# Two edits to a layered attention kernel: rotated partners by DMA instead of by a second product, and a position table that stands once per head with zeros

## The chip, the cores and the metric

The kernel runs on one core of one Trainium2 chip. The metric is the device time of one execution in microseconds (us), the median of several runs. A core has TensorE (PE; its weight loads are shown as PEld), VectorE (DVE), ScalarE (ACT), GpSimd (POOL) and SyncE (SP). In this kernel SP only issues DMAs. TensorE's granted clock is shown as a share of 2.4 GHz: 1.00 is 2.4 GHz, 0.50 is 1.2 GHz.

## The reference, cut to what matters

The input `x` is 8 sequences of 512 tokens of 128 features, float32. Each sequence goes through four layers:

```python
# layer A: attention with relative positions, 16 heads of 8
content = einsum('bihd,bjhd->bhij', q + u_bias, k)
pos     = relative_shift(einsum('bihd,jhd->bhij', q + v_bias, p))   # p = sinusoids @ Wp
x = softmax((content + pos) * scale) @ v, projected
# layer B: one-head attention of 128, then 8 experts of 512, weighted by a softmax gate
# layer C: causal attention, 16 heads of 64, with rotary positions on q and k
x1, x2 = x[..., 0::2], x[..., 1::2]
rot = stack([x1 * cos - x2 * sin, x1 * sin + x2 * cos], -1)
# layer D: a norm and one routed expert of 512
```

Two places matter here. In layer A, `pos` multiplies each query with a table of positions `p`, head by head. In layer C every feature of q and k is rotated with its partner, the feature beside it.

## The kernel before, in words

**Layout.** Activations lie features by tokens, 128 partitions by 512 columns, for one sequence at a time (the loop over `b`, 0 to 7). All engines run their own instruction lists, written out by hand in the order in which they are to run; semaphores hold them together. PSUM has 8 banks of 512 float32 columns.

**Position products (`a_pos`, L504 to L526).** Layer A of sequence b+1 needs, per head, a strip of 128 by 2560 scores of queries against positions. It is made in 5 units of one bank (512 columns) each, 80 units per sequence. A unit has two to four products, of 128, 256 or 384 columns. The stationary operand is a slice of `qv`, the moving one a slice of `pz`, both float16. Four heads lie stacked in the four groups of 32 partitions, so a product of one head uses 32 rows of the array: `qv[q, g, ...]`, `pz[q, g, ...]` with `q = quadrant(h)`. ACT or DVE then copies the bank out (`a_ext_act` L534, `a_ext_dve` L542) to one of four strips in SBUF, and SP writes a full strip to DRAM (`a_write`, L547 and L548), 1280 KB each. It is read back with a skewed access pattern, which does the shift.

**When they run.** For sequence 0 all 80 units run in a stage of their own (the lead), right after a stage that loads and splits the weights. For sequences 1 to 7 the units are spread over the layers A, B, C of the sequence before. They stand there as `fill(name)` calls, 42 names in all, between the other products: "norm" has 12 units, "m0a" to "m7b" one or two each between the experts' products, "r0" to "r9" one each at the start of layer C. Two banks take turns in each part (`RING_T`, `RING_M`). Of sequence 7 no fill is made.

**Projections of layer C (`c_w`, L1497 to L1502).** Rounds r = 0 to 15 make q (even r) or k (odd r) of two heads at once, 128 features. Weights and activations are held as float16 pairs (high and low part), so each product is three matmuls (`three`, L1474 to L1478). The partner's value comes from a second product with a table of the same weights whose neighbouring columns are swapped (`c_wqs`, `c_wks`). A round has two halves f of 256 tokens; each half fills bank 4 with the value (256 columns) and the partner's value (256 columns): 6 matmuls of 256 columns, 12 per round.

**After them.** DVE multiplies a full bank by cosine and sine (`c_turn`, L1128 to L1140, once per half), POOL adds the two parts (`c_sum`, L732), ACT rounds to the high part (`c_round`, L865), POOL makes the low part (`c_low`, L741). `ta` holds two rounds, `a32` two, `chi` and `clo` six.

**The order in layer C.** A step s_ of the loops at L969 (ACT), L1279 (DVE), L1706 (PE) and L761 (POOL) does the score of head s_+2, the projection of round s_+6, the softmax scaling of head s_, the transposes of head s_-1 (`c_transpose` L1552), and the products with v. The loops start at s_ = -6. On PE a step is: score (L1514), half 0 of the round, half of `c_v`, transposes 0 and 1, fill and down products, half 1 of the round, fill, `c_v`, transpose 2, two blocks of values (L1566), transpose 3, and in odd steps the output projection (L1577). From step -4 to -1 `c_v` makes v. For b > 0, DVE also finishes layer D of the sequence before in steps -4 and -3 (L654 to L686). The reciprocal at L1158 (`c_inverse`) marks the start of step s_ on DVE for s_ = 0 to 15.

```python
for s_ in range(-6, CH + 4):                  # PE, L1706
    ...
    c_score(s_ + 2)
    c_w(r, 0)                                 # r = s_ + 6
    c_transpose(t, 0); c_transpose(t, 1)      # t = s_ - 1
    fill(...); routed_down(...)
    c_w(r, 1)
    ...
```

## Time and profile before

| | |
|---|---|
| median of 3 runs | 2696.09 us (2694.83 to 2698.64) |
| the profiled execution, its own time | 2699.8 us |
| its span, first to last instruction | 2697.8 us |
| PE busy | 87% of the span, 16808 matmuls |
| PE weight loads busy | 52% |
| DVE, ACT, POOL busy | 67%, 65%, 27% |
| mean granted TensorE clock | 0.921 |
| DMA | 319.99 MB |

Durations below are of the profiled execution. Busy time of PE is drawn longer than the work, since a matmul's end overlaps the next one's start: where the rate matters, the distance from one start to the next is read. The execution consists of a load stage (to about 37 us), first products and norms (to 68), the lead (68 to 140), and eight sequences of about 321 us each.

### The profile page before, as it was taken

How to read it: one execution, taken by the hardware profiler on the slowest of the kernel's cores; microseconds unless marked ns; L12 is line 12 of the kernel's file. 1: busy time of each engine (PE TensorE's matmuls, PEld its weight loads, DVE VectorE, ACT ScalarE, POOL GpSimd, SP SyncE). 2: the span in 40 equal slices, each digit the busy share in tenths (PEclk: the TensorE clock that was granted, in tenths of full speed). 3: DMA queues.
4: the chain of work that ended last, by engine and by line, in shares of the span. 5: the costliest groups of instructions: out<-in, count | busy, mean ns of one | idle time of the engine just before them, and what ended most of it. 6: DMA issues, size and time to landing. Idle time of an engine off the chain costs nothing.

```text
span 2697.8 us, 46691 instructions
## 1 busy us (share of the span) xinstructions
PE 2337.9 (87%) x16808; PEld 1407.7 (52%) x16808; DVE 1799.1 (67%) x4851; ACT 1761.8 (65%) x3535; POOL 723.6 (27%) x731
## 2 busy tenths in 40 slices
PE   2578899889988899899898898988998889988897
PEld 1244555456554556545555465545655455554654
DVE  3476667856867568666677667685686756865484
ACT  3376657856777557776577666785667755775764
POOL 2000253003620136102450035400362013600362
PEclk9588989989989899989999899998999989999999
DMA  4763312533133421442205322153313342142000
GB/s 164 324 212 146 134 63 79 176 137 137 44 129 126 176 123 51 147 154 118 122 32 192 147 119 83 68 186 137 137 44 129 126 176 118 47 150 78 1 5 5
DMA packets 101046, 319.99 MB, mean 119 GB/s; under 512 B 6984, under 2 KB 16848, under 8 KB 84176
## 3 DMA queue, kind: packets, MB, share of 16 engines
q1 hardware_dynamic: 100816, 317.01, 31.3%
q8 instruction: 134, 2.20, 0.3%
q14 instruction: 96, 0.79, 0.1%
HBM read 147.12 MB, written 169.87 MB: 117 GB/s over the span
## 4 chain that ended last, share of the span: by engine, by line
PE 60%; ACT 16%; DVE 12%; issue 7%; POOL 0%; DVEq 0%; ACTq 0%
PE ps L1476 6%; PE ps L1391 6%; PE ps L1566 5%; PE ps L1478 5%; PE ps L1477 5%; PE ps L1514 5%; PE ps L1552 4%; PE ps L1404 4%; ACT v L800 3%; DVE ps L1036 3%; PE ps L519 2%; PE ps L524 2%; PE ps L474 2%; ACT pt L953 2%; PE ps L1577 2%
## 5 line engine op out<-in xcount | busy, mean ns | idle before, releaser
L800 ACT ACTIVATE v<-ps,mx 128x512 f32<-128x512 f32 x416 | 277.5, 691 | 93.4 <-DVE mx L1036 91.8
L1391 PE MATMUL ps<-k_ident,v 128*128 128x128 f32 x1664 | 252.7, 299 | 39.7 <-ACT v L800 14.8
L757 POOL TENSOR_TENSOR pt<-pt 128x512 f16<-128x512 f32 x128 | 150.3, 1175 | 489.5 <-ACT pt L953 489.2
L1391 PEld LDWEIGHTS ps<-k_ident,v 128*128 128x128 f32 x1664 | 200.6, 152 | 154.0 <-ACT v L800 57.5
L872 ACT ACTIVATE pt<-pt,mn 128x128 f32<-128x128 f32 (+3 forms) x512 | 279.6, 550 | 0.0
L1149 DVE CUSTOM_DVE_ANT_0 pt<-ps,k_mask_s 128x128 f32<-128x128 f32 (+3 forms) x512 | 236.6, 484 | 46.7 <-PE ps L1514 37.7
L1036 DVE CUSTOM_DVE_ANT_0 ps<-ps,work 128x512 f32<-128x512 f32 x352 | 235.2, 713 | 39.1 <-PE ps L1377 39.1
L1552 PE MATMUL ps<-k_ident,pt 128*128 128x128 f32 x1280 | 215.3, 284 | 30.9 <-ACT ext L886 30.8
L736 POOL TENSOR_TENSOR work<-work 128x512 f32<-128x512 f32 x128 | 162.9, 1273 | 263.0 <-DVE work L1139 182.3
L730 POOL TENSOR_SCALAR pt<-pt,inv 128x128 f32<-128x128 f32 (+1 forms) x256 | 199.0, 790 | 120.0 <-DVE inv L1158 119.4
L950 ACT ACTIVATE pt<-ps,k_m_b 128x512 f16<-128x512 f32 x256 | 177.0, 691 | 76.9 <-PE ps L1478 76.9
L519 PE MATMUL ps<-pz,qv 32*128 32x128 f16 (+2 forms) x768 | 193.3, 289 | 34.3 <-DVE ext L542 10.2
L524 PE MATMUL ps<-pz,qv 32*128 32x128 f16 (+2 forms) x768 | 195.7, 289 | 25.1 <-DVE v L542 10.3
L1171 DVE COPY ext<-ps 128x384 f32<-128x384 f32 (+2 forms) x384 | 154.6, 416 | 91.1 <-PE ps L1552 90.9
L1552 PEld LDWEIGHTS ps<-k_ident,pt 128*128 128x128 f32 x1280 | 147.9, 142 | 110.0 <-ACT ext L886 44.2
L1110 DVE TENSOR_TENSOR pt<-pt 128x512 f16<-128x512 f32 x128 | 95.1, 743 | 146.0 <-ACT pt L953 146.0
L1514 PE MATMUL ps<-pt 64*128 64x512 f16 (+3 forms) x1536 | 177.9, 300 | 10.6 <-issue 7.2
L1476 PE MATMUL ps<-s_m_w,pt 128*128 128x128 f16 x1024 | 182.6, 224 | 1.5 <-issue 1.0
L1477 PE MATMUL ps<-s_m_w,pt 128*128 128x128 f16 x1024 | 181.9, 224 | 0.0
L1478 PE MATMUL ps<-s_m_w,pt 128*128 128x128 f16 x1024 | 181.6, 223 | 0.0
L808 ACT ACTIVATE pt<-ps 128x512 f32<-128x512 f32 x272 | 152.7, 601 | 42.6 <-PE ps L1391 41.9
L953 ACT ACTIVATE pt<-ps,k_m_b 128x512 f32<-128x512 f32 x256 | 177.9, 695 | 0.0
(230 smaller groups left out, 5598.7 us busy)
## 6 DMA issues: line engine op xcount, KB each, us to landing
...
spill<-ext SPq DMA_DIRECT2D x64, 1280.0 KB, 4.5
spill<-v SPq DMA_DIRECT2D x32, 1280.0 KB, 4.5
spill<-work SPq DMA_DIRECT2D x32, 1280.0 KB, 4.4
...
xin<-in_x SPq DMA_DIRECT2D x8, 256.0 KB, 2.8
out<-xo SPq DMA_DIRECT2D x8, 256.0 KB, 4.9
```

What stands on the lines that cost most here:

```text
L519: last = pe.matmul(dst[:, lo - w * S:hi - w * S], qv[q, g, blk(i)], pz[q, g, m:m + hi - lo], start=True, stop=True)
L524: last = pe.matmul(dst[:, lo - w * S:hi - w * S], qv[q, g, i * P + 1:(i + 1) * P + 1], pz[q, g, m:m + hi - lo], start=True, stop=True)
L800: act.activation(score_rows(h)[:, i, :], bank((i + 2) % 4), ACT.Exp, bias=mx[:, h % 2, i, 0:1], scale=-1.0).then_inc(sem["a_exp_act"], 1)
L872: act.activation(p_, p_, ACT.Exp, bias=mn[:, h % 4, i:i + 1], scale=-1.0, accum_out=total[:, h % 4, i:i + 1]).then_inc(sem["c_exp_act"], 1)
L1036: dve.tensor_tensor_reduce(bank((i + 2) % 4), bank((i + 2) % 4), shifted[h % HELD][:, i, :], -A_SCALE, FAR, ALU.add, ALU.min, mx[:, h % 2, ...
L1149: dve.tensor_tensor_reduce(prob[:, h % 4, ROWS[i]:ROWS[i] + w], ps[:, at, c0:c0 + w], k["mask_s"][:, (NB - 1 - i) * P:(NB - 1 - i) * P + w ...
L1391: last = pe.transpose(bank(4 + j % 2)[:, blk(i)], score_rows(h)[:, i, blk(j)], ident[:])
L1476: pe.matmul(dst, a[0], b_[0], start=begin, stop=True, skip_group_check=True)
L1477: pe.matmul(dst, a[0], b_[1], start=False, stop=True, skip_group_check=True)
L1478: return pe.matmul(dst, a[1], b_[0], start=False, stop=True, skip_group_check=True)
L1514: last = pe.matmul(ps[:, at, c0:c0 + w], a[rows, q, blk(i)], b_[rows, kk, 0:w], start=t == 0, stop=True, skip_group_check=True)
L1552: last = pe.transpose(bank(bank_of(h, j))[:, blk(i - j)], prob[:, h % 4, ROWS[i] + j * P:ROWS[i] + (j + 1) * P], ident[:])
```

## The change

It makes two edits.

**Partners by transfer.** The swapped tables and their products go. `c_w(r)` is one product of three matmuls of 512 columns, into bank 4. DVE multiplies the same bank twice, first by the (signed) sine, then by the cosine. When the first is done, SP issues two DMAs (`c_swap`), which copy even partitions to odd ones and odd to even ones, of 64 partitions by 2 KB each, into `twin`. POOL adds `twin` to the cosine part. PE and DVE start their loops a step earlier (-7) and run a round ahead (r = s_+7); POOL and ACT keep theirs. On PE the fills and down products of a step now stand after the transposes and values, and the order of c_v, transposes and values shifts. The strips of heads 14 and 15 are written after the swaps of rounds 3 and 5 in SP's list, and the store of the output stands after all 16 swaps.

**The table once per head.** `pz` grows from 4 to 16 tables (one per head). Each holds the head's 32 rows and zeros elsewhere. `qv` stays stacked. So the position products run over all 128 rows. The table is made compactly as before, and four DMAs spread it; PE waits for them before the lead.

```diff
-SPLIT = ("c_wq", "c_wqs", "c_wk", "c_wks", "c_wv", "m_w1", "m_w2")
+WRITTEN = {3: 14, 5: 15}
+SPLIT = ("c_wq", "c_wk", "c_wv", "m_w1", "m_w2")
...
-        pz = sb("pz", [P, G, S + 4], F16)
+        pz = sb("pz", [P, AH_, S + 4], F16)
...
+        twin = work[:, S:3 * S].rearrange("p (a s) -> p a s", s=S)
-        ta = work[:, 5 * S:9 * S].rearrange("p (r f t s) -> p r f t s", r=2, f=2, t=2)
+        ta = work[:, 5 * S:9 * S].rearrange("p (r t s) -> p r t s", r=2, t=2)
...
+                sp.wait_ge(setup_pool, 2)
+                sp.wait_ge(setup_dve, len(SPLIT) - 1 + 5 + G)
+                for q in range(HG):
+                    sp.dma_start(pz[32 * q:32 * q + 32, q:AH_:HG, 1:S + 1], compact[32 * q:32 * q + 32, :, :]
+                                 ).then_inc(positions_spread, 16)
...
-                    last = pe.matmul(dst[:, lo - w * S:hi - w * S], qv[q, g, blk(i)], pz[q, g, m:m + hi - lo],
+                    last = pe.matmul(dst[:, lo - w * S:hi - w * S], qv[:, g, blk(i)], pz[:, h, m:m + hi - lo],
                                      start=True, stop=True)
...
+        def c_swap(sp, b, r):
+
+            if r >= 2:
+                sp.wait_ge(*after(b, "c_sum_pool", r - 2))
+            sp.wait_ge(*after(b, "c_turn_dve", 2 * r))
+            for odd in range(2):
+                sp.dma_start(twin[odd:P:2, r % 2, :], ta[1 - odd:P:2, r % 2, 0, :]).then_inc(swapped[r % 2], 16)
...
                     if b + 1 < B:
-                        for h in range(AH_):
+                        for h in range(AH_ - 2):
                             a_write(sp, b, h, LETTERS)
+                    for r in range(CH):
+                        c_swap(sp, b, r)
+                        if r in WRITTEN and b + 1 < B:
+                            a_write(sp, b, WRITTEN[r], LETTERS)
...
                 def c_sum(r):
                     pool.wait_ge(*after(b, "c_turn_dve", 2 * r + 1))
+                    pool.wait_ge(swapped[r % 2], 32 * (CH // 2 * b + r // 2 + 1))
...
+                    pool.tensor_tensor(a32[:, r % 2, :], ta[:, r % 2, 1, :], twin[:, r % 2, :], ALU.add).then_inc(sem["c_sum_pool"], 1)
...
-                def c_turn(r, f):
+                def c_turn(r, t):
...
-                    dve.wait_ge(*after(b, "c_w_pe", 2 * r + f))
+                    dve.wait_ge(*after(b, "c_w_pe", r))
...
-                    for s_ in range(-6, CH + 1):
-                        r, h, t = s_ + 6, s_ + 2, s_ - 1
+                    for s_ in range(-7, CH + 1):
+                        r, h, t = s_ + 7, s_ + 2, s_ - 1
...
-                def c_w(r, f):
-
-                    if r or f:
-                        pe.wait_ge(*after(b, "c_turn_dve", 2 * r + f - 1))
-                    for t, w in enumerate((("c_wq", "c_wqs"), ("c_wk", "c_wks"))[r % 2]):
-                        last = three(bank(4)[:, half_of(t)], half_pair(w, blk(r // 2)), (xh[:, half_of(f)], xl[:, half_of(f)]))
+                def c_w(r):
+
+                    if r:
+                        pe.wait_ge(*after(b, "c_turn_dve", 2 * r - 1))
+                    last = three(bank(4), half_pair(("c_wq", "c_wk")[r % 2], blk(r // 2)), (xh, xl))
                     last.then_inc(sem["c_w_pe"], 1)
...
-                    for s_ in range(-6, CH + 4):
-                        r, t = s_ + 6, s_ - 1
+                    for s_ in range(-7, CH + 4):
+                        r, t = s_ + 7, s_ - 1
...
                         if 0 <= t < CH:
                             c_transpose(t, 0)
+                        if 0 <= t < CH:
                             c_transpose(t, 1)
+                        if -5 < s_ < 0:
+                            c_v(2 * s_ + 9)
+                        if 0 <= c < NC_:
+                            c_values(c, u)
+                        if 0 <= c < NC_:
+                            c_values(c, u + 1)
+                        if 0 <= t < CH:
+                            c_transpose(t, 2)
+                        if 0 <= t < CH:
+                            c_transpose(t, 3)
                         if 2 * r < RAMP:
-                            fill("r%d" % (2 * r))
-                        if b and 2 * r in DOWN:
-                            routed_down(pe, b - 1, DOWN.index(2 * r))
-                        if r < CH:
-                            c_w(r, 1)
+                            fill("r%d" % (2 * r + 0))
+                        if b and 2 * r + 0 in DOWN:
+                            routed_down(pe, b - 1, DOWN.index(2 * r + 0))
...
```

Left out of the print: the staging of the two swapped tables, which goes with them; `compact`, a view of the buffer `v` that holds the table before it is spread; `gt`, which now lies in `ot`; and the table `c_turn`, which has the same size with sine and cosine as two rows of 512.

## Rows read from the trace of the kernel before

**Rows 1.** The page, part 4: the chain that ended last, by engine

```profile
PE 60%; ACT 16%; DVE 12%; issue 7%; POOL 0%; DVEq 0%; ACTq 0%
```

**Rows 2.** Windows of sequence 1: busy of PE, PEld, DVE, ACT, POOL, clock, DMA, GB/s

```profile
556.60:570.30 13.70, 12.42 (x48) 5.71 (x49) 6.83 (x20) 8.09 (x15) 1.27 (x2) 0.50 0.78 324
...
603.40:648.80 45.40, 42.61 (x465) 28.78 (x465) 33.56 (x78) 31.60 (x54) 18.13 (x16) 1.00 0.28 117
...
665.60:694.50 28.90, 27.14 (x189) 16.28 (x188) 18.51 (x44) 13.24 (x27) 13.19 (x11) 0.94 0.31 124
694.50:708.00 13.50, 10.73 (x92) 7.30 (x92) 13.32 (x44) 11.41 (x33) 11.33 (x13) 1.00 0.00 0
708.00:747.00 39.00, 38.85 (x305) 25.00 (x304) 34.00 (x105) 29.81 (x80) 27.17 (x29) 1.00 0.01 2
```

**Rows 3.** Timeline of PE, an odd step of layer C (start, duration, line, count)

```profile
729.42 1.30 PE L1514 MATMUL ps<-pt 64*128 64x384 f16 x12
...
731.32 0.93 PE L1552 MATMUL ps<-k_ident,pt 128*128 128x128 f32 x7
732.27 0.28 PE L1476 MATMUL ps<-qhi,s_c_wk 128*128 128x256 f16 x1
...
732.93 0.38 PE L1552 MATMUL ps<-k_ident,pt 128*128 128x128 f32 x2
...
736.06 1.31 PE L1514 MATMUL ps<-pt 64*128 64x384 f16 x12
```

**Rows 4.** Timeline of DVE: the reciprocals that open steps 0, 3, 10, 15

```profile
694.54 0.18 DVE L1158 RECIPROCAL inv<-total 128x4 f32<-128x4 f32 x1 [0.50 <-ACT pt L872]
...
707.84 0.17 DVE L1158 RECIPROCAL inv<-total 128x4 f32<-128x4 f32 x1
...
747.11 0.16 DVE L1158 RECIPROCAL inv<-total 128x4 f32<-128x4 f32 x1
...
771.34 0.18 DVE L1158 RECIPROCAL inv<-total 128x4 f32<-128x4 f32 x1 [0.94 <-ACT pt L872]
```

**Rows 5.** Timeline of PE: a position unit between two of the experts' products

```profile
610.13 0.38 PE L1478 MATMUL ps<-qhi,s_m_w 128*128 128x512 f16 x1
610.44 0.28 PE L524 MATMUL ps<-pz,qv 32*128 32x256 f16 x1
...
610.84 0.21 PE L519 MATMUL ps<-pz,qv 32*128 32x128 f16 x1
610.99 0.23 PE L1476 MATMUL ps<-s_m_w,pt 128*128 128x128 f16 x1
611.05 0.22 PE L1477 MATMUL ps<-s_m_w,pt 128*128 128x128 f16 x1
```

**Rows 6.** Timeline, start of layer C: turns on DVE, sum and low part on POOL

```profile
665.61 0.69 DVE L1139 SCALAR_TENSOR_TENSOR work<-ps,k_c_turn 128x512 f32<-128x512 f32 x1 [1.70 <-PE ps L1478]
...
677.28 0.69 DVE L1139 SCALAR_TENSOR_TENSOR work<-ps,k_c_turn 128x512 f32<-128x512 f32 x1 [1.04 <-PE ps L1478]
...
670.12 1.27 POOL L736 TENSOR_TENSOR work<-work 128x512 f32<-128x512 f32 x1 [12.45 <-DVE work L1139]
672.13 1.16 POOL L741 TENSOR_TENSOR pt<-work,pt 128x512 f16<-128x512 f32 x1 [0.74 <-ACT pt L865]
```

**Rows 7.** Timeline of PE around the "norm" fill, clock 0.50

```profile
556.43 1.95 PE L1340 MATMUL ps<-k_a_wo,work 128*128 128x128 f32 x8
...
567.66 2.07 PE L1618 MATMUL ps<-xt,k_b_wq 128*128 128x512 f32 x2
```

**Rows 8.** Windows of the load stage and of the lead, columns as in rows 2

```profile
0.00:37.00 37.00, 0.09 (x1) 0.09 (x1) 10.19 (x6) 13.36 (x8) 13.06 (x11) 1.00 0.85 299
...
68.50:125.00 56.50, 39.57 (x185) 16.26 (x185) 27.52 (x41) 22.69 (x38) 0.00 (x0) 0.50 0.83 345
```

**Rows 9.** DMA issues: count, KB each, median us from issue to landing

```profile
spill<-ext SPq DMA_DIRECT2D x64, 1280.0 KB, 4.5
...
xin<-in_x SPq DMA_DIRECT2D x8, 256.0 KB, 2.8
```

49 lines of the change are left out of this document (17 added, 32 removed).

## The prediction, made before the changed kernel ran

> **What bounds the kernel now.** The chain of waits comes first: PE holds 60% of it [rows 1], so work taken from PE can count, but only where nothing stands behind it. Then I cut one sequence (number 1; sequences 2 to 6 repeat it within 0.1 us in the marks that I read) into windows [rows 2] and ask which engine is full. There are four kinds of stretch. In the experts' stretch PE is busy 42.61 of 45.40 us and ACT 31.60: PE sets the pace. In layer C from step 3 to 9 PE is busy 38.85 of 39.00, DVE 34.00: PE again, with DVE not far behind. In steps 0 to 2 DVE is busy 13.32 of 13.50: work taken from PE is worth nothing there. In the ramp of layer C (first turn to step 0, 28.90 us) nobody is full for a simple reason: PE is drawn busy 27.14, but at a clock of 0.94 and in a chain product, turn, product. The window at 556.60 is different again: the clock is at its lower level, 1.2 GHz, for all 13.70 us.
>
> The clock needs a second look. In the lead PE is busy 39.57 of 56.50 us and the clock stays at 0.50 throughout [rows 8]; that stage has nothing but products of 32 rows. The "norm" fill, 12 such units, lies in the low window of sequence 1. The experts' products, 128 rows, hold 1.00. So rows suggest that 32-row products leave the clock low. They don't show what the clock does when the fills have 128 rows.
>
> **Part 1, half of the projection products.** Before, a round has 12 products of 256 columns; in a steady odd step the second six start at 732.27 and end where transpose 2 starts, 732.93 [rows 3]: 0.66 us. The change leaves three of 512 columns, as long as one such group. So 0.66 us of PE goes per round. The wait before the second group goes too: the seven transposes started at 731.32 and need 7 x 0.107 = 0.75 us, to 732.07, the group began at 732.27, so 0.20 us was a wait for the first turn. Together 0.86 us of the 6.64 us between scores (729.42 to 736.06).
>
> *Steps 3 to 9.* They take 747.11 - 707.84 = 39.27 us, 5.61 each [rows 4]. Two floors stand below. Steps 10 to 14 have neither turn nor projection and still take (771.34 - 747.11) / 5 = 4.85 us: a chain through softmax, transposes and copies. Steps 0 to 2, held by DVE, take (707.84 - 694.54) / 3 = 4.43 us. PE alone would give 5.61 - 0.86 = 4.75. Since the floor of 4.85 is found without turns, and DVE is busy 34.00 of 39.00, I take 5.1 for six steps, a gain of 0.5 each, 3.0. Step 9 loses its round entirely (rounds now run a step ahead) and should fall to about 4.9, a gain of 0.7. Sum 3.7 us per sequence; bounds 1.5 (5.4 per step) and 5.3 (4.85 per step).
>
> *The ramp.* It gets a seventh round. Before: first turn 665.61, end of the second turn of round 2 at 677.28 + 0.61 = 677.9, then 16.6 us to the reciprocal at 694.54 [rows 4, 6], in which DVE is nearly full with layer D's end, v copies, minima and three rounds' turns. That tail stays the same 16.6, with rounds 4 to 6 in place of 3 to 5. So the question is when round 3's turns end. New chain from the first turn: sine turn 0.65, transfer L, sum 1.27, rounding on ACT plus handover 0.74 (the idle before the low part), low part 1.16 [rows 6], second sum 1.27, then the turns of round 3, which wait for the sum of round 1, 1.3. L is in no row. Nearest: `xin`, 256 KB in one DMA, 2.8 us from issue to landing; a strip of 1280 KB takes 4.5 [rows 9]. A swap is 256 KB in two DMAs, so I take 2.8; as bounds 1.5 (about half of `xin`) and 7.3 (behind a strip on the same queue, 2.8 + 4.5, as the strips of heads 14 and 15 do to rounds 4 and 6). Sum 0.65 + 2.8 + 1.27 + 0.74 + 1.16 + 1.27 + 1.3 = 9.2; before, 12.3. PE can hold this back: round 1's product now stands behind two fills and two down products, which at the lower clock add some 2 us. I take 11 for 12.3 before, plus 1.2 of first product and norm stretch with the clock up: a gain of 2.5 us per sequence, bounds -2 and 4.6, for sequences 0 to 6. Sequence 7 has no fills, its ramp is already short: nothing.
>
> The Trainium skill ("DMA: Bandwidth & Descriptors", two cost components) puts a fixed 2.0 us on a DMA plus bytes over 436 GB/s. By that, with 128 KB, a swap would be 2.3 us, and the ramp 0.5 us shorter than my sum.
>
> In the steady steps the transfer is covered: rounds run one step (over 4.4 us) ahead of POOL, which scales 1.5 us and makes a low part before it sums. Cover gone, each round would cost up to L.
>
> **Part 2, 128 rows.** *Changes of shape.* In the experts' stretch 512 columns take 0.213 us, but the position product begins 0.31 after the last one (610.13 to 610.44); 128 columns take 0.053, but the experts' product begins 0.15 after the last position product (610.84 to 610.99) [rows 5]. 0.097 us is lost each time, 0.19 per fill; 15 fills lie in the stretch, 2.85 us. With one shape it should go; PE is full 94% of the time and some fills wait for a copy: 2.3 us, bounds 0 and 2.8. Elsewhere (13 fills of layer B) PE mostly waits anyway: 0.5.
>
> The skill ("TensorEngine Tiling (Array Packing)", key properties) says that a change of tiling mode drains TensorE; the 0.097 us agrees.
>
> *The clock.* Around the "norm" fill eight projection products take 1.95 us and the first two of layer B 2.07 [rows 7], at 1.2 GHz. At twice the clock they would take about half. Twelve units of ACT copies lie between, and ACT is busy 8.09 of the 13.70 us, so at most 5.6 us can go. I take the eight products whole (1.0) and the rest at even odds (0.8): 1.8, bounds 0 and 5.6.
>
> *Weights.* Every 128-row product reloads 128 columns of weights, as the experts' products do; those start 0.06 us apart for 128 columns (610.99, 611.05), so the load is hidden. The skill ("TensorE: Matmul & The Clock Gate", part 3) says that a weight load overlaps running matmuls only when the row group differs, which speaks against the change: by that each product would bare its load. It is a rival below.
>
> *Lead and load stage.* The lead moves 345 GB/s at a DMA share of 0.83 and its copies leave gaps; I take 0, bound -5. Two tables of 512 KB are not loaded: at 299 GB/s [rows 8] 3.5 us, less since issuing also holds the stage: -2.5. The larger memset of `pz` lies on POOL, which has 23.94 of 37 us free there; the four spreading DMAs (some 5 us) land before PE gets to the lead, behind norms and transposes to 68.
>
> **The sum.** 8 x 3.7 (steady) + 7 x 2.5 (ramp) + 7 x 2.3 (experts) + 7 x 2.3 (layer B) + 2.5 = 81.8 us. Against the profiled execution: 2699.8 - 81.8 = 2618. It lies 3.7 us above the median, so the median becomes 2696.1 - 81.8 = 2614.
>
> **The rivals.**
> *A, only part pays (0.22).* DVE takes over layer C (it is busy 87% already, and the ramp has one round of turns more, 1.3 us), and the clock falls anyway. Left: 8 x 1.5 + 7 x 2.3 + 7 x 0.5 + 2.5 = 34; time 2662. For it: the floors of rows 4. Against: PE full in both stretches.
> *B, the transfer becomes the loop: slower (0.06).* `ta` and `twin` hold two rounds, so turn, transfer, sum, turn of round r+2 closes a ring: (0.65 + L + 1.27 + 0.2) / 2 per round. In steady steps it decides from L = 2 x 5.1 - 2.1 = 8.1 us, in the ramp (4.1 per round) from about 6. If the 64-partition pieces took L = 11, a round would cost 6.6: the ramp of seven rounds 46 us for 29, +17, the other nine rounds 1.0 more each than before, +9; less 2.8 of part 2, +23 per sequence, some 185 in all: 2881. Against: 2.8 us for 256 KB.
> *C, weight loads are bared: slower (0.03).* 1536 position products, some 0.1 us each, 154 us: 2614 + 154 = 2768. Against: rows 5.
> *D, more than I take (0.09).* Steady steps at 4.85 and the clock up through layer B: 2614 - 8 x 1.6 - 7 x 3.5 = 2577.
> *E, the clock shows nothing of 128 rows (inside the forecast):* 7 x 1.8 = 13 less gain, 2627.
>
> **How the numbers follow.** Forecast 0.60. The range reaches from D (2577) to just beyond A (2662): 2575 to 2668. Faster by over 0.2% (5.4 us, about what a measurement of this kernel can tell from no change): forecast, A, D, 0.90; within 0.2%: 0.02, from the low end of A; slower 0.08, B and C.
>
> **What would show it.** Right: the second projection group gone; reciprocals of steps 3 to 9 about 5.1 us apart; the ramp near 26 us; products follow position products without the 0.1 us; DVE's sequence of rounds ahead of POOL by a step, swaps landing 2 to 3 us after issue; the low window at the "norm" fill cut. Wrong: sums on POOL that wait for a swap in every round (B), distances of 0.15 us and more between 128-column position products (C), or steps still above 5.4 us with DVE full (A).

## The result and the profile after

The changed kernel takes 2570.18 us (median of 4 runs, 2567.21 to 2577.5) where the kernel before takes 2697.36 in the same call: ratio 0.9533, 95% interval [0.951, 0.9555]. That is 127 us, against 82 forecast, and below the low end of the range (2575).

The page of the changed kernel: span, busy times, granted clock, chain by engine, two groups and the swaps' DMA line.

```profile
span 2569.0 us, 44770 instructions
...
PE 2160.6 (84%) x15656; PEld 1294.9 (50%) x15656; DVE 1775.4 (69%) x4849; ACT 1743.8 (68%) x3533; POOL 730.0 (28%) x731
...
PEclk8589989999999999999998999999999999989998
...
PE 49%; ACT 19%; DVE 15%; issue 9%; POOL 1%; DMA 1%; SPq 0%; DVEq 0%; ACTq 0%; POOLq 0%
...
L527 PE MATMUL ps<-pz,qv 128*128 128x128 f16 (+2 forms) x768 | 187.3, 272 | 50.7 <-ACT ext L542 16.3
...
L758 POOL TENSOR_TENSOR work<-work 128x512 f32<-128x512 f32 x128 | 169.9, 1327 | 91.7 <-DMA work<-work 55.7
...
work<-work SPq DMA_DIRECT2D x256, 128.0 KB, 2.0
```

PE's share of the chain fell from 60% [rows 1] to 49%; ACT, DVE and "issue" took what PE gave up. The 256 DMAs of the swaps (two per round) land 2.0 us after their issue in the median.

Windows of the changed kernel, sequence 1, columns as in rows 2: output projection of layer A to the first product of layer B (the "norm" stretch), on to the first up product, the experts, the ramp, steps 0 to 2, steps 3 to 9, steps 10 to 14, and the lead.

```profile
536.84:545.37 8.53, 6.59 (x45) 3.44 (x46) 6.09 (x19) 7.62 (x14) 1.26 (x2) 1.00 0.93 385
545.37:569.08 23.71, 19.52 (x134) 14.28 (x134) 15.70 (x29) 10.70 (x22) 0.00 (x0) 1.00 0.60 249
578.03:623.82 45.79, 43.53 (x513) 32.86 (x514) 33.03 (x78) 33.44 (x56) 18.07 (x16) 1.00 0.34 140
635.25:658.80 23.55, 21.59 (x142) 11.31 (x140) 17.45 (x46) 12.63 (x27) 13.28 (x11) 1.00 0.58 229
658.80:674.59 15.79, 10.14 (x61) 5.76 (x62) 14.95 (x42) 11.38 (x32) 11.81 (x12) 0.87 0.15 55
674.59:711.80 37.21, 34.55 (x242) 19.80 (x240) 33.34 (x104) 29.21 (x80) 27.70 (x28) 0.97 0.14 51
711.80:734.76 22.96, 21.91 (x163) 13.50 (x162) 14.70 (x54) 18.64 (x54) 9.06 (x11) 1.00 0.26 92
...
68.50:125.00 56.50, 37.57 (x175) 15.63 (x173) 25.60 (x37) 21.49 (x36) 0.00 (x0) 0.51 0.87 359
```

Windows of the kernel before at the same marks, for the three stages whose boundaries differ from [rows 2], and for steps 10 to 14. Ramp and steps 0 to 9 stand in rows 2 (between the reciprocals themselves steps 0 to 2 take 13.3 us, steps 3 to 9 39.3).

```profile
556.40:567.70 11.30, 9.99 (x46) 4.75 (x46) 5.90 (x19) 7.76 (x14) 1.27 (x2) 0.51 0.83 346
567.70:593.60 25.90, 21.70 (x133) 14.06 (x134) 16.17 (x29) 10.67 (x22) 0.00 (x0) 0.95 0.49 204
603.40:653.20 49.80, 47.01 (x514) 33.12 (x513) 34.02 (x78) 33.48 (x56) 18.13 (x16) 0.97 0.32 133
...
747.10:771.30 24.20, 22.30 (x160) 13.08 (x160) 15.64 (x54) 18.78 (x53) 9.90 (x12) 1.00 0.25 88
```

Cutting all eight sequences at such marks gives the whole difference. The columns "table" and "transfer" are two of the experiments below, each against the kernel before; "table" holds the 128-row table alone, "transfer" all the rest of the change. All in us, sums over the sequences:

| stage | forecast | change | table alone | transfer alone |
|---|---|---|---|---|
| load stage and lead | -2.5 | -4.0 | -0.3 | -2.3 |
| layer B, to the first down product | -16.1 (with the stretch to the first turn) | -41.5 | -40.4 | -1.8 |
| experts | -16.1 | -25.7 | -25.5 | -1.8 |
| experts' end to the first turn | (above) | -6.0 | -6.6 | -0.3 |
| ramp of layer C | -17.5 | -31.9 | -19.1 | -11.1 |
| steps 0 to 2 | 0 | +18.1 | -1.6 | +19.2 |
| steps 3 to 9 | -29.6 | -22.5 | 0 | -25.5 |
| steps 10 to 14 | 0 | -10.1 | 0 | -10.1 |
| rest of layer C, to the next layer B | 0 | -5.4 | +5.4 | -5.3 |
| sum | -81.8 | -128.8 (spans) | -87.9 | -38.8 |

The parts add up: -87.9 - 38.8 = -126.7 for -128.8 together. Each column comes from one profiled execution. By the medians of the runs the table alone is worth 95 us and the transfer alone 37: the four runs of the table alone lie between 2596 and 2612 us, and the profiled one is the slowest of them. Two rows have scatter of their own size: the stretch of load stage and lead reads 236.6 to 239.4 us in the kernel before and the three variants that differ from it in layer C alone, and 231.9 to 236.2 in such variants of the change; the rest of layer C reads 758 to 764 us in runs of the change whose code there is the same. So two things need a cause: why the table is worth 88 us and more where some 32 were taken, and what happens in steps 0 to 14 of layer C, where three rows of the table differ from the forecast, one of them with the other sign. One reading of the clock goes with the first: the records show 427.7 us at 1.2 GHz in the span before and 273.9 after.

### The profile page after: what moved, and what is told of

The parts are those of the page before. It is cut to its first block, busy times and chain, and to the rows that moved or that the text cites. A ratio compares the mean times of both kernels' runs of the same rounds, so it can differ in the third digit from the quotient of the medians.

```text
span 2569.0 us, 44770 instructions
## 1 busy us (share of the span) xinstructions
PE 2160.6 (84%) x15656; PEld 1294.9 (50%) x15656; DVE 1775.4 (69%) x4849; ACT 1743.8 (68%) x3533; POOL 730.0 (28%) x731
## 3 DMA queue, kind: packets, MB, share of 16 engines
q1 hardware_dynamic: 121584, 350.06, 36.4%
## 4 chain that ended last, share of the span: by engine, by line
PE 49%; ACT 19%; DVE 15%; issue 9%; POOL 1%; DMA 1%; SPq 0%; DVEq 0%; ACTq 0%; POOLq 0%
PE ps L1411 6%; PE ps L1585 5%; PE ps L1496 4%; PE ps L1424 4%; PE ps L1498 4%; PE ps L1497 4%; PE ps L1533 3%; ACT v L821 3%; DVE ps L1057 3%; ACT pt L893 3%; PE ps L1571 2%; PE ps L482 2%; DVE pt L1169 2%; PE ps L1596 2%; DVE ext L1191 2%
## 5 line engine op out<-in xcount | busy, mean ns | idle before, releaser
L1411 PE MATMUL ps<-k_ident,v 128*128 128x128 f32 x1664 | 245.8, 294 | 40.4 <-ACT v L821 15.3
L1411 PEld LDWEIGHTS ps<-k_ident,v 128*128 128x128 f32 x1664 | 194.9, 149 | 151.5 <-ACT v L821 56.6
L1057 DVE CUSTOM_DVE_ANT_0 ps<-ps,work 128x512 f32<-128x512 f32 x352 | 235.1, 713 | 31.9 <-PE ps L1397 31.9
L1169 DVE CUSTOM_DVE_ANT_0 pt<-ps,k_mask_s 128x128 f32<-128x128 f32 (+3 forms) x512 | 231.3, 481 | 31.8 <-PE ps L1533 28.8
L1571 PE MATMUL ps<-k_ident,pt 128*128 128x128 f32 x1280 | 210.9, 295 | 23.2 <-DVE ext L1191 16.2
L527 PE MATMUL ps<-pz,qv 128*128 128x128 f16 (+2 forms) x768 | 187.3, 272 | 50.7 <-ACT ext L542 16.3
L532 PE MATMUL ps<-pz,qv 128*128 128x128 f16 (+2 forms) x768 | 187.9, 271 | 32.3 <-DVE v L550 11.1
L1533 PE MATMUL ps<-pt 64*128 64x512 f16 (+3 forms) x1536 | 189.0, 307 | 30.3 <-POOL pt L762 26.3
L1571 PEld LDWEIGHTS ps<-k_ident,pt 128*128 128x128 f32 x1280 | 152.7, 148 | 119.8 <-issue 72.2
L1191 DVE COPY ext<-ps 128x384 f32<-128x384 f32 (+2 forms) x384 | 148.8, 414 | 88.3 <-PE ps L1571 88.0
L1585 PE MATMUL ps<-ext,v 128*64 128x512 f32 (+3 forms) x1024 | 176.6, 467 | 38.5 <-ACT work L913 37.8
L758 POOL TENSOR_TENSOR work<-work 128x512 f32<-128x512 f32 x128 | 169.9, 1327 | 91.7 <-DMA work<-work 55.7
L1131 DVE TENSOR_TENSOR pt<-pt 128x512 f16<-128x512 f32 x128 | 89.0, 696 | 131.8 <-ACT pt L974 131.8
L1496 PE MATMUL ps<-s_m_w,pt 128*128 128x128 f16 x1024 | 174.8, 219 | 2.0 <-issue 1.0
## 6 DMA issues: line engine op xcount, KB each, us to landing
work<-work SPq DMA_DIRECT2D x256, 128.0 KB, 2.0
```

The source lines that it names most:

```text
L532: last = pe.matmul(dst[:, lo - w * S:hi - w * S], qv[:, g, i * P + 1:(i + 1) * P + 1], pz[:, h, m:m + hi - lo], start=True, stop=True)
L1057: dve.tensor_tensor_reduce(bank((i + 2) % 4), bank((i + 2) % 4), shifted[h % HELD][:, i, :], -A_SCALE, FAR, ALU.add, ALU.min, mx[:, h % 2, ...
L1169: dve.tensor_tensor_reduce(prob[:, h % 4, ROWS[i]:ROWS[i] + w], ps[:, at, c0:c0 + w], k["mask_s"][:, (NB - 1 - i) * P:(NB - 1 - i) * P + w ...
L1191: dve.tensor_copy(probt[:, h % 4, COLS[j]:COLS[j] + S - j * P], bank(bank_of(h, j))[:, 0:S - j * P]).then_inc(sem["c_pt_dve"], 1)
L1411: last = pe.transpose(bank(4 + j % 2)[:, blk(i)], score_rows(h)[:, i, blk(j)], ident[:])
L1496: pe.matmul(dst, a[0], b_[0], start=begin, stop=True, skip_group_check=True)
```

## The experiments

### The table alone, and the transfer alone

**e1_rows32**: the changed kernel with its position products back on 32 rows.

```diff
-  pe.matmul(..., qv[:, g, blk(i)], pz[:, h, m:m + hi - lo], ...)
+  q = slice(32 * (h % HG), 32 * (h % HG) + 32)
+  pe.matmul(..., qv[q, g, blk(i)], pz[q, h, m:m + hi - lo], ...)
```

> The changed kernel with its position products back on the 32 rows of the head (the tables are the same): the transfer of partners alone. Theory as measured so far (the 128 rows bring more than the 4.6 us per sequence that were forecast, through the clock and the lost shape changes in five stretches): slower than the changed kernel by 7 x 9 to 11, 63 to 80 us, so 2633 to 2650 us; experts' stretch (first to last down product) back from 45.8 to about 49.8 us, attention output to up products back from 32.2 to about 37. Rival (the transfer brings most and the rows only the forecast 4.6): slower by 32 us, near 2602, experts' stretch 48.

Measured: 2662.87 us (2660.61 to 2669.28), ratio 0.987 [0.9852, 0.9887]. That is slower than either forecast: going back to 32 rows costs 92.7 us, more than the theory had.

**e2_zeros**: the kernel before with the table of 128 rows. The swapped weight tables made room for it, and the plain ones stand in their place: the partner's value is left out of the rotation, every product is still issued, and two tables fewer are loaded.

```diff
-  pz = sb("pz", [P, G, S + 4], F16)
+  pz = sb("pz", [P, AH_, S + 4], F16)
-  qv[q, g, blk(i)], pz[q, g, m:m + hi - lo]
+  qv[:, g, blk(i)], pz[:, h, m:m + hi - lo]
-  (("c_wq", "c_wqs"), ("c_wk", "c_wks"))[r % 2]
+  (("c_wq", "c_wq"), ("c_wk", "c_wk"))[r % 2]
```

> The kernel before with 128-row position products alone. Projections still take twelve products of 256 columns per round; the two swapped weight tables are left out (the plain tables stand in their place) to make room, so the partner values are not the rotated ones. Theory: 2697 less 7 x 10 and 3 for the load stage: 2620 to 2635; steps 0 to 3 of layer C stay 13.3 us, steps 10 to 15 stay 24.2. Rival (rows bring 4.6 per sequence): 2660.

Measured: 2604.68 us (2596.45 to 2611.83), ratio 0.9649 [0.962, 0.9679], below both forecasts. Windows of its sequence 1, the same stages:

```profile
540.69:549.21 8.52, 6.59 (x45) 3.44 (x45) 6.08 (x19) 7.61 (x14) 1.27 (x2) 1.00 0.93 386
549.21:572.92 23.71, 19.52 (x133) 14.27 (x134) 15.70 (x29) 10.71 (x22) 0.00 (x0) 1.00 0.60 250
581.88:627.69 45.81, 43.55 (x512) 32.85 (x513) 33.04 (x78) 33.48 (x56) 18.09 (x16) 1.00 0.34 140
```

These are the changed kernel's windows to 0.03 us. Nearly everything from the output projection of layer A to the first turn comes from the table (72.5 us over the sequences, where the transfer alone gives 3.9).

### Rows, clock and shape

**e3_rows64** and **e4_experts32** change the number of rows: 64 rows everywhere, and 32 rows in the fills between the experts' products ("m0a" to "m7b") alone.

```diff
 # e3_rows64
+  q = slice(64 * (h % HG // 2), 64 * (h % HG // 2) + 64)
 # e4_experts32
+  q = slice(32 * (h % HG), 32 * (h % HG) + 32) if name and name[0] == 'm' else slice(0, P)
```

> The changed kernel with position products on the 64 rows that hold the head's 32 and 32 of zeros. The change of array shape stays, the rows double. If the gain is the shape change alone, this equals the 32-row run, and the lead stays at clock 0.50. If rows raise the clock, part of the gain in layer B comes back (the low window at the norm fill shorter than 13.7 us) while the experts' stretch, already at 1.00, stays at its 32-row time but for its last 3.4 us.

> The changed kernel with 32 rows in the fills of the experts' stretch only. Theory: that stretch has 15 fills, each 0.19 us for two shape changes, and one low window of 3.4 us at its end: 2.3 + 1.7 = 4.0 us per sequence, 28 us in all, 2598. Rival (shape only): 2.3 per sequence, 16 us, 2586.

Measured: e3_rows64 2639.98 us (2634.62 to 2647.18), ratio 0.9783 [0.9758, 0.9807]. e4_experts32 2593.95 us (2589.57 to 2598.9), ratio 0.9609 [0.9587, 0.963].

**e9_layerb32**: 32 rows in the fills from "tail" to "wo", that is around and in layer B, alone.

```diff
+  q = slice(32 * (h % HG), 32 * (h % HG) + 32) if name in LAYER_B_FILLS else slice(0, P)
```

> The changed kernel with the position products back on 32 rows in the fills between a sequence's output projection of layer A and the end of layer B alone; experts, ramp, layer C and the lead keep 128 rows. Rows theory (32-row products leave the clock at 1.2 GHz where they fill PE's waits, and their excess is paid where they fill): wo to bq 11.3 us again (8.5 in the changed kernel), bq to up 25.9 (23.7), up to the first down product 9.4 to 9.9, experts 45.8 to 48 with the clock's inheritance; 7 x 5.0 to 6.5 = 35 to 46 us, 2605 to 2616. Rival (layer B waits for other engines, so only the shape change of 0.1 us a fill is paid): 7 x 0.5 = 4 us, about 2574.

Measured: 2612.55 us (2610.63 to 2626.12), ratio 0.9693 [0.9667, 0.9719]: the rows theory's range, not the rival's 2574. The experts' window of e4_experts32, and the two of layer B with the experts' of e9_layerb32 behind them:

```profile
582.68:630.85 48.17, 45.37 (x514) 31.54 (x513) 34.04 (x78) 33.48 (x56) 18.13 (x16) 1.00 0.32 134
```

```profile
544.97:556.24 11.27, 9.99 (x45) 4.75 (x46) 5.83 (x19) 7.72 (x14) 1.27 (x2) 0.51 0.82 343
556.24:582.22 25.98, 21.77 (x134) 14.19 (x135) 16.21 (x29) 10.67 (x22) 0.00 (x0) 0.95 0.50 205
591.98:637.79 45.81, 43.55 (x512) 32.83 (x513) 33.03 (x78) 33.48 (x56) 18.09 (x16) 1.00 0.34 140
```

e4_experts32 takes the experts' term apart. With 32 rows and the clock at 1.00 in the whole stretch it is 48.17 us; with 128 rows 45.79: 2.38 us for changes of shape, where 2.3 was forecast. The kernel before took 49.80 at a mean clock of 0.97: the other 1.6 us are clock. This low clock is not carried over from layer B. In the kernel before, sequence 1 has 1.00 from 597.6 to 648.6 us, and the clock falls only at the end of the stretch:

```profile
648.60:652.20 3.60, 3.60 (x34) 3.54 (x34) 0.67 (x2) 1.88 (x2) 0.00 (x0) 0.53 0.88 360
```

With 32 rows in the experts' fills alone this window comes back in only one of sequences 1 to 6 (49.76 us; the others 48.17), so the run lies at 2594 us, between the theory's 2598 and the rival's 2586. With 32 rows everywhere (e1_rows32) it comes back in four of the six. What decides between them is not shown.

e9_layerb32 gives back the low clock of layer B with one edit (11.27 us at 0.51 for 8.53 at 1.00), 40.7 us over the sequences, and leaves the experts as they were. So 32-row products in a stretch whose other work is the same leave the clock at 1.2 GHz, and 128-row products leave it at 2.4. 64 rows do not help much:

```profile
540.26:549.65 9.39, 7.42 (x45) 3.58 (x45) 5.83 (x19) 7.82 (x14) 1.27 (x2) 0.87 0.93 385
549.65:576.67 27.02, 23.04 (x133) 15.00 (x134) 16.21 (x29) 10.75 (x22) 0.00 (x0) 0.92 0.50 207
```

The first window is nearer to 128 rows, the second longer than with 32 in e9_layerb32 (25.98), and the whole kernel keeps 70 us of the 93 that 32 rows cost. The changes of shape cost as much with 64 rows as with 32 (the experts take 48.4 us at 1.00), so the clock of the first window (0.87 for 0.51) goes with the rows and not with the shape.

### Steps 0 to 2: DVE beside POOL

In sequence 1 of the changed kernel they take 15.79 us, before 13.3. From one reciprocal to the next, steps 0, 1 and 2 took 4.23, 4.79 and 4.29 us before and take 4.22, 6.39 and 5.18 now. Over all sequences step 1 grew by 11.1 us and step 2 by 7.2. DVE, then POOL, of the changed kernel in step 2:

```profile
670.56 0.68 DVE L1156 TENSOR_TENSOR work<-ps,k_c_turn 128x512 f32<-128x512 f32 x1
671.16 1.36 DVE L1183 TENSOR_SCALAR pt<-pt,inv 128x384 f32<-128x384 f32 x1
672.44 0.55 DVE L1191 COPY ext<-ps 128x384 f32<-128x384 f32 x1
```

```profile
669.67 1.50 POOL L751 TENSOR_SCALAR pt<-pt,inv 128x128 f32<-128x128 f32 x2 [2.55 <-DVE inv L1178]
671.14 1.16 POOL L762 TENSOR_TENSOR pt<-work,pt 128x512 f16<-128x512 f32 x1
672.25 1.39 POOL L758 TENSOR_TENSOR work<-work 128x512 f32<-128x512 f32 x1
```

And PE, which waits for the copy:

```profile
671.44 0.44 PE L1571 MATMUL ps<-k_ident,pt 128*128 128x128 f32 x2 [0.36 <-ACT ext L907]
673.04 0.33 PE L1571 MATMUL ps<-k_ident,pt 128*128 128x128 f32 x1 [1.17 <-DVE ext L1191]
```

DVE's scaling (L1183) takes 0.42 us where nothing holds it (steps 11 to 15) and 1.36 here: POOL started its subtraction 0.02 us sooner, at 671.14, ended it at 672.30, and DVE ends 0.22 us later. The mean of the 128 scalings rose from 705 ns to 817. The Trainium skill ("SBUF — State Buffer", two separate sides) calls the port pair of DVE and GpSimd an exclusive lock, held for a whole instruction; the ends 0.22 us apart agree, and they are found in ten steps of sequence 1 (0 to 8 and 10). Three theories were put to the chip: this collision, the clock (the window above has 0.87), and the order on PE.

**e5_scale_later** and **e6_scale_first** move that one instruction in DVE's step, **e7_repeat** issues a projection twice, **e8_order** puts transpose 2 back ahead of the values.

```diff
 # e5_scale_later: behind the masks of the next head
-  c_scale(s_)                 # behind c_turn(r, 0)
   c_turned(t, 1); c_min(h + 1, 0); c_min(h + 1, 1)
+  c_scale(s_)
 # e6_scale_first: behind the reciprocal
   c_inverse(s_)
+  c_scale(s_)
   c_min(h, 2); c_min(h, 3); c_turn(r, 0)
-  c_scale(s_)
 # e7_repeat
+  for _ in range(2 if 6 <= r <= 9 else 1):
       last = three(bank(4), half_pair(...), (xh, xl))
 # e8_order
+  c_transpose(t, 2)
   c_values(c, u); c_values(c, u + 1)
-  c_transpose(t, 2)
```

> The changed kernel with one instruction per step of layer C moved on DVE: the scaling of the probabilities' third row block (128x384) stands behind the mask additions of the next head, just ahead of the second rotation product, instead of behind the first. Question: why steps 0 to 3 take 15.8 to 16.1 us in the changed kernel where they took 13.3. Collision theory (the scaling takes 0.41 us alone, and 1.3 to 1.5 us when POOL's subtraction of 1.16 us starts just before it; with half of the rotation's products gone DVE comes to it at just the wrong moment): the scalings of steps 0 to 6 fall to 0.4 to 0.8 us, steps 0 to 3 to 13.3 to 14.2 us, 8 x 1.6 to 2.5 = 13 to 20 us less, 2550 to 2557 us. Clock theory (the halved projections leave TensorE's clock at 1.2 GHz for 3.4 to 6.8 us of these steps): scalings short, steps 0 to 3 stay at 15.8 to 16.1 us, time 2567 to 2573. Order theory (the copies of transposes 1 to 3 come late because the values stand ahead of them on PE): as the clock theory.

> The same instruction moved the other way: DVE scales straight behind its reciprocal, ahead of the mask additions, at the moment when POOL starts its own two scalings (0.75 us each). Collision theory: what matters is which of the two engines runs beside it. If DVE comes first, the scaling takes 0.41 us and the gain is that of the move later, 2550 to 2557 us; if POOL's two are on their way first, each scaling takes 1.2 to 1.9 us in all 16 steps of a sequence, about 1 us more of DVE in a step on which DVE decides: steps 3 to 10 rise from 36.0 to 39 to 43 us, and the time to 2590 to 2640. Clock and order theories: no change in steps 0 to 3 (15.8 to 16.1 us) beside what the scaling itself costs.

> The changed kernel with the three matmuls of the rotation's projection issued twice in units 6 to 9 (steps -1 to 2): the output is unchanged, PE carries as many projection columns there as the kernel before did. Clock theory: the 1.2 GHz stretches of steps 0 to 3 (3.4 to 6.8 us) shrink to those of the kernel before (none to 3.4), steps 0 to 3 fall to 13.5 to 14.5 us, time 2553 to 2562. Collision theory: the clock may rise, but the DVE scalings still take 1.3 to 1.5 us; three more matmuls of 0.2 us a step lie before the rotation product: steps 0 to 3 stay at 15.5 to 16.5 us, time 2568 to 2582.

> The changed kernel with PE's third transpose of a head ahead of the two value products of its step instead of behind them. Order theory: the copy of that transpose comes about 0.9 us sooner on DVE, and the next head's transposes no longer wait for it: steps 0 to 3 fall by 1 to 2.5 us, steps 3 to 10 by up to 3, time 2535 to 2562. Collision and clock theories: steps 0 to 3 stay at 15.5 to 16.5 us, time 2565 to 2580.

Measured:

| | us | ratio | steps 0 to 2 | steps 3 to 9 | steps 10 to 14 |
|---|---|---|---|---|---|
| the change | 2570.18 | 0.9533 [0.951, 0.9555] | 127.7 | 291.7 | 183.7 |
| e5_scale_later | 2551.53 | 0.945 [0.9435, 0.9464] | 115.9 | 284.7 | 183.7 |
| e6_scale_first | 2545.81 | 0.943 [0.9415, 0.9446] | 116.9 | 277.8 | 183.7 |
| e7_repeat | 2578.44 | 0.9549 [0.9531, 0.9567] | 128.1 | 287.8 | 183.7 |
| e8_order | 2616.41 | 0.9693 [0.9674, 0.9711] | 128.0 | 315.8 | 194.2 |

(Stages in us over all eight sequences.) The group of the scalings in the change, then in e6_scale_first:

```profile
L1183 DVE TENSOR_SCALAR pt<-pt,inv 128x384 f32<-128x384 f32 x128 | 104.6, 817 | 0.6
```

```profile
L1183 DVE TENSOR_SCALAR pt<-pt,inv 128x384 f32<-128x384 f32 x128 | 56.1, 438 | 4.5
```

Both moves take 11 to 12 us out of steps 0 to 2, and out of steps 3 to 9 they take 7 and 14 more. Of the 11 to 12, 4.4 lie in step 0, which had not grown, and 6.5 in step 2, which in sequence 1 is then as short as before (4.22 and 4.38 us for 4.29): there the collision is the cause. e6_scale_first beats both kernels: 2545.81 us, a further 24 us. I had allowed for POOL to come first there; it does not. DVE starts at 665.83, POOL at 665.89, and now POOL is the one that is held (its first scaling takes 819 ns in the mean where it took 632), and the steps get shorter all the same:

```profile
665.62 0.18 DVE L1178 RECIPROCAL inv<-total 128x4 f32<-128x4 f32 x1
665.83 0.42 DVE L1183 TENSOR_SCALAR pt<-pt,inv 128x384 f32<-128x384 f32 x1
```

```profile
665.89 1.73 POOL L751 TENSOR_SCALAR pt<-pt,inv 128x128 f32<-128x128 f32 x2 [1.89 <-DVE inv L1178]
```

Step 1 keeps its length: 52.5 us over the sequences in the change, 51.5 and 52.5 with the moves, 41.4 before. There the clock theory holds. Step 1 alone, in the kernel before (sequences 1 and 0), in the change (1 and 3) and in e7_repeat (1):

```profile
698.76:703.55 4.79, 4.77 (x42) 2.96 (x36) 4.65 (x17) 4.01 (x11) 4.31 (x5) 1.00 0.00 0
375.94:382.29 6.35, 6.28 (x42) 3.82 (x38) 4.89 (x17) 4.12 (x11) 4.28 (x5) 0.75 0.00 0
```

```profile
663.02:669.41 6.39, 5.69 (x33) 3.00 (x27) 5.55 (x16) 4.01 (x11) 3.90 (x5) 0.73 0.12 44
1266.01:1272.72 6.71, 6.66 (x35) 3.37 (x30) 4.84 (x16) 4.01 (x11) 3.90 (x5) 0.62 0.11 40
```

```profile
664.32:669.67 5.35, 4.98 (x37) 2.50 (x32) 4.50 (x16) 4.01 (x11) 4.05 (x5) 1.00 0.14 51
```

PE is busy for 89% of this step or more, in most of these lines for nearly all of it. The kernel before has the low clock there in two of its eight sequences, and they take 6.3 us; the other six take 4.79. The change has it in all eight (0.55 to 0.76), with less work on PE than before. e7_repeat puts work back: in the three sequences in which the clock is then up step 1 takes 5.35 us, in the five others 6.7 to 8.0, so that the stage as a whole stays as long (128.1 us for 127.7). So of the 18 us some 11 stand in step 1 and go with the clock, and 7 in step 2 and are the collision. That nothing else lengthens step 1 is not shown: at a clock of 1.00 it was still 5.35 us with the repeated product, and 5.71 in the one such sequence of e5_scale_later.

The order theory fails for steps 0 to 2. But e8_order found something else: 46 us lost, in steps 3 to 9 (+24), 10 to 14 (+10.5) and the rest of layer C (+10).

### Is it the collision anywhere, and what does the transfer cost?

**e11_before_first** makes the move of e6_scale_first in the kernel before. **e10_noswap** and **e12_first_noswap** drop the DMAs, from the change and from e6_scale_first: POOL adds the tile's own rows, so the exchange of partners is left out.

```diff
 # e10_noswap, e12_first_noswap
-  for odd in range(2):
-      sp.dma_start(twin[odd:P:2, r % 2, :], ta[1 - odd:P:2, r % 2, 0, :])...
-  pool.wait_ge(swapped[r % 2], ...)
-  pool.tensor_tensor(a32[:, r % 2, :], ta[:, r % 2, 1, :], twin[:, r % 2, :], ALU.add)
+  pool.tensor_tensor(a32[:, r % 2, :], ta[:, r % 2, 1, :], ta[:, r % 2, 0, :], ALU.add)
 # e11_before_first, and e12_first_noswap too
   c_inverse(s_)
+  c_scale(s_)
   ...
-  c_scale(s_)
```

> The changed kernel without the transfer of the partners: POOL's sum adds the tile's own rows instead, so the exchange of rotation partners is left out of the computation. If POOL's wait for the transfer (2.8 us from the first product to the second landing) decides anywhere in layer C, steps 0 to 3 or 3 to 10 fall: by up to 2.5 us a sequence if it is what made steps 0 to 3 long, 2550. Collision theory: the subtraction and the scaling start from the same releases, only the sum moves; steps 3 to 10 stay at 36.0, steps 0 to 3 at 15 to 16; the write strips that wait behind the swaps on SP go sooner, 2562 to 2572.

> The kernel before with DVE's scaling of the third row block straight behind the reciprocal, as in the run that was faster than the changed kernel. It took 705 ns in the mean there, 0.41 alone, with seven of 16 steps beside POOL. If the collision costs DVE time wherever it falls: scalings 0.42 us, up to 0.9 us in each of four or five steps of a sequence, 8 x 2 to 4 = 16 to 32 us less, 2666 to 2682, and the gain has nothing to do with the change. If the collisions of the kernel before lay where something else decided (its steps 3 to 10 being held by the four rotation products): 2690 to 2700, and the collision became a cost by the change.

> The version with the scaling behind the reciprocal, and without the transfer of the partners (POOL's sum adds the tile's own rows: the exchange of rotation partners is left out). With the collisions gone, what is left of the transfer's price shows here alone: if the swap is covered, steps 0 to 3 stay at 13.9 to 15.1 us and 3 to 10 at 34.7, time 2540 to 2548; if POOL's wait holds the steps, step 1's interval of 6.2 us goes to 4.2 and the time to 2515 to 2530.

Measured: e10_noswap 2558.34 us, ratio 0.9485 [0.9463, 0.9507]; e12_first_noswap 2529.89 us, ratio 0.9374 [0.936, 0.9388]; e11_before_first 2721.81 us, ratio 1.0087 [1.007, 1.0104].

Without the swaps e6_scale_first is 16 us shorter. 13.8 of them lie in the ramp (198.2 to 184.4 us), 4.2 in steps 0 to 2, none in steps 3 to 9 (277.8 both): the transfer is covered in the steady steps, as forecast. What it costs in the ramp is uneven. From the first turn to the end of round 3's turns, sequences 1 to 5 take 9.27 us each without swaps and 9.4 to 11.9 with them, and in the two longest of these (and in sequence 7) the clock is down as well, which it is not without swaps. The guess that the interval of 6.2 us at step 1 is a wait for a swap was wrong: it is 5.6 to 6.5 us without any. The total fell into the range of that guess (2515 to 2530) all the same, by luck. e10_noswap lies 12 us below the change by the medians; its ramp is 5.7 us shorter.

e11_before_first missed both of its forecasts. Its scalings took 74.1 us in sum for 90.2, and the kernel became 22 us slower, +3.4 in steps 0 to 2, +7.4 in steps 3 to 9, +12.2 in the rest of layer C. So fewer collisions are no gain by themselves. In the kernel before, the time of DVE that they took was not the time that was missing; what the earlier scaling pushes back, the mask additions and the first of two turns with PE's second group behind it, is my explanation, and only argued. e14_before_order_first below adds to it: with the values ahead of transpose 2 the same move costs 3 us in all, inside the scatter of the runs, and the 12 us in the rest of layer C are gone.

### The order of the values

The transfer's column above had gained in steps 3 to 14; e8_order said that the order of PE's instructions, which the same edit shifts, holds as much. Four runs take them apart.

**e13_before_order**, **e14_before_order_first** (with the scaling moved too), **e15_first_order** (e6_scale_first with the old order), **e16_first_between**.

```diff
 # e13_before_order, e14_before_order_first
-  c_transpose(t, 2)
   c_values(c, u); c_values(c, u + 1)
+  c_transpose(t, 2)
   c_transpose(t, 3)
 # e15_first_order: the edit of e8_order, in e6_scale_first
 # e16_first_between
-  c_transpose(t, 1)
   c_values(c, u)
+  c_transpose(t, 1)
   c_values(c, u + 1)
```

> The kernel before with one edit on PE: transpose 2 of a head stands behind the two value blocks of its step, next to transpose 3, as in the changed kernel. Order alone (transpose 2 has to wait for the copy of an earlier transpose, and the values of 1.7 us fill that wait): where PE is not full, steps 10 to 15, 24.2 us become 23.0 per sequence, and the tail a little less, 8 x 1.3 + 10 = 20 us less; in steps 3 to 9 PE is busy 38.85 of 39.00 us, so at most 1 us a sequence there: 2670 to 2682. If the order is the whole of what the changed kernel gains in steps 3 to 15: steps 3 to 10 fall to 36 to 37 as well, 2640 to 2660. If the order pays only together with the halved projections: 2693 to 2705.

> The kernel before with both edits, transpose 2 behind the values and DVE's scaling behind its reciprocal. The scaling alone cost 22 us here. If that cost was the old order's (late scaled rows reached transpose 2 late or early copies were pushed back): both together come near the order alone or better, 2655 to 2682. If the cost of 22 us lies in the four rotation products, which are pushed back by 0.4 us each step: the order alone plus 22, 2690 to 2705.

> The faster version (changed kernel, scaling behind the reciprocal) with transpose 2 back ahead of the values. Halved projections as the source: against the run of 2545.8 it loses 0 to 15 us, 2546 to 2561, and steps 3 to 10 stay below 36. Order as the source: it loses the 46 us that the changed kernel lost by the same edit, 2585 to 2600, steps 3 to 10 at 38 to 39.5 and steps 10 to 15 at 24.2.

> The faster version with transpose 1 between the two value blocks of its step instead of ahead of them. If the values should stand wherever a transpose waits for the copy before it, the wait ahead of transpose 1 is filled too: steps 10 to 15 fall from 23.0 to 21.5 to 22.7, steps 3 to 10 by 0 to 2, 2515 to 2543. If the copy of transpose 1 is what transposes 2 and 3 wait for, it comes later by a value block of 0.9 us and the chain of copies grows: 2555 to 2620.

| | us | ratio | steps 3 to 9 | steps 10 to 14 |
|---|---|---|---|---|
| before | 2697.36 | 1 | 314.2 | 193.8 |
| e13_before_order | 2684.18 | 0.9942 [0.9924, 0.996] | 315.1 | 183.9 |
| e11_before_first | 2721.81 | 1.0087 [1.007, 1.0104] | 321.6 | 194.3 |
| e14_before_order_first | 2687.36 | 0.9939 [0.9919, 0.9959] | 323.4 | 183.8 |
| e8_order (change, old order) | 2616.41 | 0.9693 [0.9674, 0.9711] | 315.8 | 194.2 |
| e15_first_order | 2587.99 | 0.958 [0.9559, 0.96] | 293.8 | 194.3 |
| e16_first_between | 2596.5 | 0.961 [0.9591, 0.9629] | 306.5 | 193.8 |
| the change | 2570.18 | 0.9533 [0.951, 0.9555] | 291.7 | 183.7 |
| e6_scale_first | 2545.81 | 0.943 [0.9415, 0.9446] | 277.8 | 183.7 |

Read steps 10 to 14 first: 183.7 to 183.9 us with transpose 2 behind the values, 193.8 to 194.3 with the old order and with transpose 1 between them, whatever else was changed. That gain belongs to the order alone. Steps 3 to 9 are different. The order alone gives nothing there (315.1 for 314.2; PE is busy 39.23 of 39.38 us of sequence 1). e13_before_order, 2684 us, lies between the first theory's range (to 2682) and the third's (from 2693), and far from the second's. Half the projections with the old order give nothing either (e8_order, 315.8) while the collisions stay, and 20 us without them (e15_first_order, 293.8). Halved projections and new order together give 22.5, and with the collisions gone 36.4. e14_before_order_first came out between its two forecasts: the order's gain stays whole in steps 10 to 14, and the move of the scaling still costs 8 us in steps 3 to 9. e15_first_order has the order theory's total, but in steps 3 to 9 it stands at 36.7 us a sequence, between the two theories: neither was whole. e16_first_between, 2596 us, came out in the range of its second forecast, but PE waits no longer for DVE's copies than in e6_scale_first (3.2 us for 3.7 in total), so the reason given there is not shown.

The clock has a part in these sums too. Steps 3 to 9 of a sequence with the clock at 1.00 throughout take 39.27 us in the kernel before, 38.56 in e8_order (sequence 7 alone; 39.2 to 40.2 at 0.96), 36.72 in e15_first_order, 35.98 in the change (four sequences; 36.7 to 37.2 at 0.95 to 0.97 in the others) and 34.72 in e6_scale_first. So at one clock the halved projections alone are worth 0.7 us, the new order on top of them 2.6, and the collisions 1.3.

PE's waits ahead of the transposes say why (us in total, times, longest), in the kernel before (L1552), the changed kernel and e8_order (both L1571):

```profile
PE ps L1552 <- ACT ext L886: 30.8, 56, 1.8
```

```profile
PE ps L1571 <- DVE ext L1191: 16.2, 22, 1.2
...
PE ps L1571 <- ACT ext L907: 6.6, 14, 1.0
```

```profile
PE ps L1571 <- ACT ext L907: 68.1, 119, 1.8
...
PE ps L1571 <- DVE ext L1191: 10.8, 12, 1.2
```

Transpose 2 goes into the bank that ACT clears by copying transpose 0. In the kernel before, a second projection group and fills stand between the two in the steps that have rounds, and the wait shows 56 times. With that group gone and the old order it shows 119 times, 68.1 us; with the values between them, 6.6. So by halving the projections the change took away what filled PE's wait, and by moving the values it put something else in its place.

## Why the prediction was wrong, point by point

- **The clock of layer B: mis-sized, the largest error.** "I take the eight products whole (1.0) and the rest at even odds (0.8): 1.8." With the 0.5 for shapes 2.3 us per sequence were taken, 16.1 in all; the stages from there to the first turn gave 47.5. The norm stretch alone lost 2.8 us a sequence, the next 2.2, and the two behind it 2 more. The bound of 5.6 was made from one window. The low clock reaches over its end [rows 7], to 570.2 us, and comes back in three windows of its own: ahead of the experts, at their end and around the first turn. The row that I had pointed the right way: rows 8 with a clock of 0.50 at a busy share of 0.70. I read it and gave it even odds. It pointed there by luck, since the lead keeps its low clock with 128 rows.
- **The experts: right in mechanism and size for the shapes,** 2.3 taken and 2.38 measured; the 1.3 us a sequence of low clock at the end of the stretch (25.7 over 7 is 3.7) were not in the sum.
- **The ramp: 2.5 taken, 4.6 came** (31.9 over 7; sequence 7 gained nothing, as forecast), 19.1 from the table and 11.1 from the transfer in sum. Two terms were off. The stretch to the end of round 3's turns was put at 11 us and took 9.4 to 11.5 (12.4 before, to the end of round 2's). The tail behind it, "the same 16.6", took 14.1; with the transfer alone it takes 14.3 too, with the table alone 16.4. So the transfer shortened it; why is not shown. A swap pair took 2.8 us at the start of sequence 1 as taken (issued 635.97, landed 638.76).
- **Steps 3 to 9: 3.7 taken, 2.8 came** (22.5 over 8; 3.3 where the clock stays up), but not for the reason given. The forecast put it all on 0.86 us of PE's time a round. That alone is worth 0.7 us a sequence with the clock up and nothing over all sequences (e8_order); it needs the values ahead of transpose 2. The change's description names that shift of order, and my sum costs it at nothing.
- **Steps 10 to 14 and the end of layer C: taken as nothing, 10.1 and 5.4** (the second no larger than the scatter of that stage). This is the step that a rule of costing each moved instruction would have caught. "A chain through softmax, transposes and copies", I wrote of 4.85 us a step, and used it as a floor; the change moved an instruction of that chain and took it to 4.6.
- **Steps 0 to 2: taken as unchanged, 18.1 us longer.** DVE was seen to be full (13.32 of 13.50), and from that "work taken from PE is worth nothing there". In step 1 PE is as full (4.77 of 4.79 us), and with less work its clock was low in all eight sequences: 11 of the 18 us go with that. The other 7 are the collision. The scaling's mean of 705 ns for 0.41 us of work was not looked at; it was the only sign that where DVE's instructions fall against POOL's matters.
- **Load stage and lead:** 4.0 for 2.5, within the scatter of this stretch. The lead's clock stayed low with 128-row products too (0.51), at a DMA share of 0.87; zero was right.
- **The rivals.** A (only part pays) did not come. B (transfer as the loop) did not come: a swap takes 2.0 us, not 8. C (weight loads bared) did not come: two position products start 0.11 us apart for 256 columns, and one of 128 columns is followed 0.06 us later by the next product.

```profile
584.87 0.27 PE L532 MATMUL ps<-pz,qv 128*128 128x256 f16 x1
584.98 0.33 PE L527 MATMUL ps<-pz,qv 128*128 128x256 f16 x2
...
585.26 0.22 PE L527 MATMUL ps<-pz,qv 128*128 128x128 f16 x1
585.32 0.22 PE L1496 MATMUL ps<-s_m_w,pt 128*128 128x128 f16 x1
```

  The experts' product starts 0.06 us after the last position product, where it was 0.15 [rows 5]. D (more than taken, 2577) was nearest, with its reason half right: the clock was up through layer B, the steady steps were not at 4.85 (5.2, and 4.96 without collisions). The chances have a slip: B and C are 0.09 together, not 0.08.

What stays open: why the scaling behind the reciprocal costs the kernel before 22 us with the old order and 3 with the new, how much of step 1's length is left with the clock up in the changed kernel as it stands, why the transfer shortens the tail of the ramp, and why the clock of the lead stays low with 128 rows.
